# Edge softmax of a graph layer: picking one of fifty columns by mask and sum, or by an added term and a maximum

## What was changed

In the first stage the transposes of the high parts (`src_hi`) go. In their place two rows per edge are written to memory in bf16: h, the high part minus 25, and h(h+1). In `edge_softmax` a fourth matmul per tile adds -2^100 (k - h)^2, where k is the column's number minus 25. It is the product of four rows (two constant ones, h and h(h+1)) with four rows of `push` (two bf16 parts of -2^100 k^2, then 2^100 (2k + 1), then -2^100). The column of the edge's own group gets zero and every other one a large negative number. VectorE then takes one maximum over the 50 columns, straight from PSUM. The masks of GpSimd and ScalarE, the multiply and the sum go. GpSimd issues its 50 scatters in a row, ScalarE issues two small DMAs per unit (the two rows), the broadcasts have four buffers and not two, and VectorE fills the `far` and `push` tiles ahead of the loop. The core of the diff:

```diff
+                ch.inc(dve.tensor_copy(wb[:, 0, :], wi[:, :]))
                 ch.inc(dve.memset(zero[:, :], 0.0))
                 ch.link(dve.tensor_scalar(si[:, :], si[:, :], 7, None, ALU.arith_shift_right))
                 ch.link(dve.tensor_copy(hi[:, :], si[:, :]))
+                ch.link(dve.tensor_scalar(hi[:, :], hi[:, :], float(MID), None, ALU.subtract))
+                ch.inc(dve.tensor_copy(wb[:, 1, :], hi[:, :]))
+                ch.link(dve.scalar_tensor_tensor(out=wb[:, 2, :], in0=hi[:, :], scalar=1.0, in1=hi[:, :], op0=ALU.add, op1=ALU.mult))
...
-                for j in range(JT):
-                    dve.wait_ge(s_hi, j + 1)
-                    dve.tensor_copy(T["src_hi"][:, j:COLS:JT], pt[:, :]).then_inc(s_hr, 1)
...
-                pe.wait_ge(s_kz, 1)
-                to_tiles(pe, s_hi, s_hr, 0, pt, ident, hi)
-                pe.wait_ge(s_hr, JT)
+                pe.wait_ge(s_tiles, 1)
...
-            bcs = t1("l_lo", [P, 2, UA * P], BF16)
+            bcs = t1("l_lo", [P, SLOTS, UA * P], BF16)
+            far = t1("l_far", [P, SLOTS, UA * P], BF16)
             pick = t1("l_pick", [P, 2, UA * P], BF16)
             own = t1("l_own", [P, 1])
-            mask = t1("l_mask", [P, 2, UA, K])
-            one = t1("l_one", [P, 1])
-            picked = t1("l_picked", [P, 2, UA, H, K])
+            at_k, sq_k, back_k = t1("l_at", [P, K]), t1("l_sq", [P, K]), t1("l_sqb", [P, K])
+            whole_k, rest_k = t1("l_whole_k", [P, K], BF16), t1("l_rest_k", [P, K], BF16)
+            push = t1("l_push", [P, H, K], BF16)
...
                 def _(pool):
...
-                    for part in range(5):
-
-                        for k in range(NT // 5 * part, NT // 5 * (part + 1)):
-                            pool.indirect_dma_start(er_dram, bass.IndirectOffsetOnAxis(ap=T["first_edge"][:, k:k + 1], axis=0),
-                                                    elr[:, k, er_col:er_col + H], None, bounds_check=P * COLS - 1,
-                                                    oob_is_err=False).then_inc(s_er, 16)
-                        with pool.Fori(10 * part, min(10 * part + 10, AIT)) as i:
-                            for u in range(2):
-
-                                gated(pool, "pool", s_rd, i * 2 + (u + 1))
-                                at = T["src_hi"][:, bass.ds(i * (2 * UA) + u * UA, UA)]
-                                pool.tensor_tensor(mask[:, u, :, :], numbers, bcast(at, K), ALU.subtract).then_inc(s_diff, 1)
+                    for k in range(NT):
+                        pool.indirect_dma_start(er_dram, bass.IndirectOffsetOnAxis(ap=T["first_edge"][:, k:k + 1], axis=0),
+                                                elr[:, k, er_col:er_col + H], None, bounds_check=P * COLS - 1,
+                                                oob_is_err=False).then_inc(s_er, 16)
...
+                    def load_far(first, n, r):
+                        gated(act, "act", s_mm, first + (n + 1))
+                        for a in range(2):
+                            row = D["far"][a][bass.ds(first * (UA * P) + n * UA * P, UA * P)]
+                            act.dma_start(far[64 + 32 * a:65 + 32 * a, r, :], row.rearrange("(a e) -> a e", a=1)).then_inc(s_far[r], 16)
+
                     act.dma_start(D["terms"].rearrange("(k p) c -> p k c", p=P), elr[:, :, :]).then_inc(s_tab, 16)
-                    act.wait_ge(s_one, 1)
-                    with act.Fori(0, AIT) as i:
-                        for u in range(2):
-
-                            gated(act, "act", s_diff, i * 2 + (u + 1))
-                            act.activation(mask[:, u, :, :], mask[:, u, :, :], ACT.Square).then_inc(s_sq, 1)
-                            act.wait_ge(s_sq, i * 2 + (u + 1))
-                            act.activation(mask[:, u, :, :], mask[:, u, :, :], ACT.Relu, bias=one[:, :], scale=-1.0).then_inc(s_mask, 1)
+                    act.wait_ge(s_rows, 3)
+                    with act.Fori(0, rounds) as i:
+                        for r in range(SLOTS):
+                            load_far(i * SLOTS, r, r)
...
+                    with sp.Fori(0, rounds) as i:
+                        for r in range(SLOTS):
+
+                            gated(sp, "sp", s_pk, i * SLOTS + (r + 1))
+                            row = D["src_lo"][bass.ds(i * (SLOTS * UA * P) + r * UA * P, UA * P)]
+                            sp.dma_start(bcs[:, r, :], row.partition_broadcast(P)).then_inc(s_lo[r], 16)
...
-                    with pe.Fori(0, AIT) as i:
-                        for u in range(2):
-                            pe.wait_ge(s_pk, i * 2 + (2 + u + 1))
-
-                            gated(pe, "pe", s_rd, i * 2 + (u + 1))
-                            for q in range(UA):
-                                for part in range(3):
-                                    mm = pe.matmul(banks[u][:, q, 0:H * K], pick[:, u, q * P:(q + 1) * P],
-                                                   parts[:, part, :], start=part == 0, stop=part == 2)
-                            mm.then_inc(s_mm, 1)
+                    def unit(first, n, r, landed):
+
+                        gated(pe, "pe", s_far[r], landed + 32)
+                        gated(pe, "pe", s_rd, first + (n + 1))
+                        pe.wait_ge(s_pk, first + (SLOTS + n + 1))
+                        for q in range(UA):
+                            edges = slice(q * P, (q + 1) * P)
+                            pe.matmul(banks[n % 2][:, q, 0:H * K], far[:, r, edges], push[:, :, :].rearrange("p h k -> p (h k)"),
+                                      start=True, stop=False)
+                            for part in range(3):
+                                mm = pe.matmul(banks[n % 2][:, q, 0:H * K], pick[:, n % 2, edges], parts[:, part, :],
+                                               start=False, stop=part == 2)
+                        mm.then_inc(s_mm, 1)
+
+                    pe.sem_inc(s_mm, SLOTS)
+                    pe.wait_ge(s_push, 1)
+                    with pe.Fori(0, rounds) as i:
+                        for r in range(SLOTS):
+                            unit(i * SLOTS, r, r, i * 32)
...
-                    dve.memset(one[:, :], 1.0).then_inc(s_one, 1)
+                    dve.memset(far[:, :, :], 0.0).then_inc(s_rows, 1)
+                    dve.wait_ge(s_rows, 1)
+                    for row in (0, 32):
+                        dve.memset(far[row:row + 1, :, :], 1.0).then_inc(s_rows, 1)
                     for h in range(H):
                         ch.inc(dve.tensor_copy(whole[:, h, :], elr[:, :, h]))
+                    ch.inc(dve.memset(push[:, :, :], 0.0))
+                    ch.inc(dve.memset(val[:, UNITS * UA:ETP, :], 0.0))
+                    ch.inc(dve.tensor_scalar(at_k[:, :], iota[:, 0:K], float(MID), None, ALU.subtract))
                     ch.link(dve.tensor_copy(own[:, :], T["node"][:, 0:1]))
+                    dve.sem_inc(s_rd, 2)
+                    dve.sem_inc(s_pk, SLOTS)
...
-                    with dve.Fori(0, AIT) as i:
-                        ch.enter(i, 4)
-                        for u in range(2):
-                            m = mask[:, u, :, :]
-                            gated(dve, "dve", s_mask, i * 2 + (u + 1))
-                            dve.wait_ge(s_mm, i * 2 + (u + 1))
-                            ch.inc(dve.tensor_tensor(
-                                picked[:, u, :, :, :], banks[u][:, :, 0:H * K].rearrange("p t (h k) -> p t h k", h=H),
-                                bass.AP(m.tensor, m.offset, [list(m.ap[0]), [K, UA], [0, H], [1, K]]), ALU.mult))
-                            ch.wait()
-                            dve.sem_inc(s_rd, 1)
-                            one_hot(u, i * 16 + 32)
-                            ch.inc(dve.tensor_reduce(val[:, bass.ds(i * (2 * UA) + u * UA, UA), :],
-                                                     picked[:, u, :, :, :], AX_X, ALU.add))
-                        ch.leave(AIT)
+
+                    ch.link(dve.tensor_tensor(sq_k[:, :], at_k[:, :], at_k[:, :], ALU.mult))
+                    ch.link(dve.tensor_scalar(sq_k[:, :], sq_k[:, :], -FAR, None, ALU.mult))
+                    ch.link(dve.tensor_copy(whole_k[:, :], sq_k[:, :]))
+                    ch.link(dve.tensor_copy(back_k[:, :], whole_k[:, :]))
+                    ch.inc(dve.tensor_tensor(rest_k[:, :], sq_k[:, :], back_k[:, :], ALU.subtract))
+                    ch.link(dve.tensor_scalar(at_k[:, :], at_k[:, :], 2.0 * FAR, FAR, ALU.mult, ALU.add))
+                    for h in range(H):
+                        ch.inc(dve.tensor_copy(push[0:1, h, :], whole_k[0:1, :]))
+                        ch.inc(dve.tensor_copy(push[32:33, h, :], rest_k[32:33, :]))
+                        ch.inc(dve.tensor_copy(push[64:65, h, :], at_k[64:65, :]))
+                        ch.inc(dve.memset(push[96:97, h, :], -FAR))
                     ch.wait()
+                    dve.sem_inc(s_push, 1)
+
```

(104 more changed lines are left out.)

2 lines of the change are left out of this document (removed).

## The program it belongs to

```python
z = (x @ W).reshape(num_nodes, heads, d)
el = jnp.einsum('nhd,hd->nh', z, a_l)
er = jnp.einsum('nhd,hd->nh', z, a_r)
e = el[src] + er[dst]
e = jnp.where(e > 0, e, NEG_SLOPE * e)
m = jax.ops.segment_max(e, dst, num_segments=num_nodes)
ex = jnp.exp(e - m[dst])
...
h = gat_layer(node_feats, W1, al1, ar1, b1, src, dst, N)      # layer a, 2 heads
h = jax.nn.relu(h.reshape(N, HEADS * HID))
out = gat_layer(h, W2, al2, ar2, b2, src, dst, N)             # layer b, 1 head
```

## The kernel as it stood

| | before |
|---|---|
| time, median of 3 runs | 6943.73 us (6932.7 to 6944.03) |
| profiled execution: its time, its span | 6937.22 us, 6935.5 us |
| layer a, a stretch of the loop (330 to 440 us) | PE busy 67.31, DVE 97.53, ACT 42.45, POOL 56.05 of 110 us; granted clock 0.79; DMA share 0.32, 110 GB/s |
| layer b, a stretch of the loop (3400 to 3500 us) | PE busy 56.36, DVE 78.19, ACT 53.04, POOL 72.67 of 100 us; granted clock 0.67; DMA share 0.49, 162 GB/s |
| layer a, before its loop (200 to 228 us) | PE busy 4.89, DVE 2.84, ACT 6.24, POOL 12.86 of 28 us |

### Its profile

The page is one execution under the profiler, slowest core; times in us unless marked ns, Lnnn a source line. Parts: engine busy times, 40 slices in busy tenths (PEclk is TensorE's granted clock), DMA queues, the critical chain, the costliest instruction groups (busy, mean ns, idle before and its releaser), DMA issues. The chain is left out here.

```text
span 6935.5 us, 136817 instructions
## 1 busy us (share of the span) xinstructions
PE 5434.1 (78%) x31788; PEld 4303.1 (62%) x31788; DVE 3833.3 (55%) x7200; ACT 3075.5 (44%) x7368; POOL 3707.9 (53%) x3773
## 2 busy tenths in 40 slices
PE   4566288888888888886555888888888885999999
PEld 2455166666666666663544566666666654888888
DVE  5689656555555555555776665566566554222222
ACT  4233144444444444443553555555555552333333
POOL 3554366666666666662765777777777770000000
PEclk8778577777777777768667999999999987999999
DMA  5333133333333333333442333343333332000000
GB/s 195 90 111 119 43 95 99 92 97 98 95 97 96 97 97 95 97 96 65 161 147 86 114 114 114 113 115 114 113 115 114 113 112 83 6 6 6 6 6 5
DMA packets 292084, 630.93 MB, mean 91 GB/s; under 512 B 80543, under 2 KB 159146, under 8 KB 291915
## 3 DMA queue, kind: packets, MB, share of 16 engines
q0 software_dynamic: 162080, 431.46, 21.9%
q1 hardware_dynamic: 116698, 196.26, 8.6%
q10 hardware_dynamic: 13264, 2.76, 0.6%
HBM read 582.80 MB, written 47.42 MB: 91 GB/s over the span
## 5 line engine op out<-in xcount | busy, mean ns | idle before, releaser
L856 POOL DMA_INDIRECT g_row<-ztab,g_idx x1616 | 1540.4, 953 | 658.4 <-issue 481.0
L856 POOL DMA_INDIRECT w_row<-ztab,w_idx x1616 | 1535.4, 950 | 486.2 <-issue 430.6
L1002 PE MATMUL g_ps<-g_scaled,g_onehot 128*128 128x258 f32 x3232 | 1492.7, 555 | 356.7 <-DVE acc L1087 238.0
L1292 PE MATMUL w_ps<-w_scaled,w_onehot 128*128 128x257 f32 x3232 | 1122.9, 440 | 354.5 <-ACT w_scaled L1224 236.1
L1224 ACT ACTIVATE w_scaled<-w_row,ex 128x256 f32<-128x256 f32 x1616 | 815.3, 509 | 885.8 <-DMA w_row<-ztab,w_idx 882.9
L1087 DVE TENSOR_TENSOR acc<-acc,g_ps 128x258 f32 x1616 | 683.1, 423 | 935.1 <-PE g_ps L1002 808.8
L1368 DVE TENSOR_TENSOR acc<-acc,w_ps 128x257 f32 x1616 | 681.9, 422 | 766.3 <-PE w_ps L1292 692.9
L948 ACT ACTIVATE g_scaled<-g_row,ex 128x128 f32<-128x128 f32 x3232 | 985.8, 389 | 124.1 <-DMA g_row<-ztab,g_idx 95.9
L1002 PEld LDWEIGHTS g_ps<-g_scaled,g_onehot 128*128 128x128 f32 x3232 | 667.9, 255 | 515.8 <-ACT g_scaled L948 349.1
L1292 PEld LDWEIGHTS w_ps<-w_scaled,w_onehot 128*128 128x128 f32 x3232 | 528.3, 202 | 682.6 <-ACT w_scaled L1224 541.8
L1008 PEld LDWEIGHTS g_pK<-g_v,g_KF 128*128 128x128 f32 x3178 | 772.4, 270 | 198.0 <-issue 58.8
(11 more groups left out here) (376 smaller groups left out, 6836.4 us busy)
## 6 DMA issues: line engine op xcount, KB each, us to landing
l_loa<-src_lo_d SPq DMA_DIRECT2D x100, 512.0 KB
l_lob<-src_lo_d SPq DMA_DIRECT2D x100, 512.0 KB
g_row<-ztab,g_idx POOLq DMA_INDIRECT x1616, 2.8
w_row<-ztab,w_idx POOLq DMA_INDIRECT x1616, 2.8
xtab<-acc SPq DMA_DIRECT2D x1, 6400.0 KB, 28.2
ztab<-zs SPq DMA_DIRECT2D x50, 128.0 KB, 1.7
g_x<-xtab SPq DMA_DIRECT2D x50, 128.0 KB
ztab<-z_zs SPq DMA_DIRECT2D x50, 128.0 KB, 1.7
```

Source lines behind the costliest of these rows:

```text
L856: pool.indirect_dma_start(G[n][:, :], None, ztab, bass.IndirectOffsetOnAxis(ap=idx[:, slot, first + n:first + n + 1], axis=0)).then_inc(s_ ...
L1002: pe.matmul(ps[n % NB][:, :], OH[:, m, :], GS[:, m, :], start=True, stop=True).then_inc(s_mm, 1)
L1292: pe.matmul(ps[n % NB][:, :], OH[:, m, :], GS[:, m, :], start=True, stop=True).then_inc(s_mm, 1)
```

## A guess before measuring

VectorE was taken to bound the edge-softmax loops, sharing the bound with GpSimd's masks in layer b. 6944 - 130 (layer a) - 106 (layer b) + 20 (fills) - 8 (dropped transposes) = 6720 us, range 6660 to 6800.

## On the chip

Change in run time: -4.6%.

The changed kernel takes 6619.86 us (median of 4 runs, 6604.08 to 6625.46) against 6940.06 us before (also 4 runs): a ratio of 0.9536, 95% interval 0.9517 to 0.9556, so 320 us less. The forecast was 6720 us with a range of 6660 to 6800. The profiled execution took 6625.46 us with a span of 6623.6 us.

A forecast was written before the change was run, and what follows sets the result against it.

The forecast's parts named there:

- VectorE bounds layer a, GpSimd's masks share the bound in layer b: Edge-softmax loops before: VectorE busy 97.53 of 110 us in layer a, sharing the bound with GpSimd's masks in layer b.
- One maximum takes as long as the sum: Both edge-softmax loops: VectorE's one maximum from PSUM was taken at the sum's 1.81 and 0.98 us per unit.
- TensorE becomes the bound in layer a: Changed loops: 64 matmuls at 3.1 and 1.85 us bound layer a; both engines about even in layer b.
- With some loss I take 3.4 and 2.15 us per unit: Changed loops: expected time per unit in layers a and b, above TensorE's 3.1 and 1.85 us at full clock.
- the 333 and 211 us of the sum: Changed loops of layers a and b: 98 units at 3.4 and 2.15 us, saving 130 and 106 us.
- the forecast's 244 GB/s and 0.74: Broadcasts of 512 KB in 2.15 us: expected rate and DMA share, near enough to the limit to cost some waits.
- 463 and 317 us: Edge-softmax loops before, layers a and b: the lengths from which 333 and 211 us were subtracted.
- The granted clock rises: TensorE in the two loops: clock expected to rise from 0.79 and 0.67, where it idled 40%; experts had 0.95.
- the forecast's milder miss: Both loops: clock stays at half, 5.1 and 2.9 us per unit, leaving the time near 6950 us.
- The fills and the first stage: VectorE's fills ahead of each loop add about 10 us per layer; transposes dropped from the first stage give back about 8.
- The strongest way to a slower kernel: Both loops: row loads land late behind broadcasts, units over 5.2 us, 1019 us against 780, 7190 in all; slower 0.03.

## Review

### Why the forecast named the right bounds and too small a gain

**The main cause.** VectorE bounded the edge-softmax loops with two passes over PSUM-sized data per unit, a multiply and a sum, and the change leaves one. Putting a second pass back into the changed kernel (the maximum done twice) raised it from 6619.86 to 6808.76 us, with 116.4 us of it in layer a's loop and 56.3 us in layer b's, 173 of the 316 us that the two loops had lost. The loops of all kernels but one, from the first matmul to the first transpose behind the loop:

| | layer a, us | layer b, us | kernel, us |
|---|---|---|---|
| before | 469.5 | 326.3 | 6940.06 |
| before, masks worked out once | 437.8 | 280.4 | 6851.85 |
| the same, no wait for VectorE's own multiply | 408.8 | 279.1 | 6838.63 |
| changed, maximum twice | 407.2 | 245.0 | 6808.76 |
| changed, two broadcast buffers | 291.3 | 267.8 | 6705.83 |
| changed | 290.8 | 188.7 | 6619.86 |
| changed, without the added matmul | 252.5 | 175.7 | 6585.23 |

In layer a the steps add up: 31.7 us for the masks, 29.0 us for VectorE's wait for its own multiply and 116.4 us for the second pass make 177.1 of 178.7 us. In layer b the masks are 45.9 us, the second pass is 56.3 us, and the 35.4 us between them (280.4 to 245.0) belong to the wait and to the broadcast buffers, which no run takes apart. The pass there is worth that much only with four buffers: between the two kernels with two buffers, one with two passes and one with a single pass, lie 11 us (279.1 and 267.8).

**"VectorE bounds layer a, GpSimd's masks share the bound in layer b": right.** With the masks worked out once, the old kernel gained 31.7 us in layer a and 45.9 us in layer b, 78 us of 316. VectorE had waited 31.2 and 45.3 us for masks there.

**"One maximum takes as long as the sum": right.** It took 1.82 and 0.99 us against 1.81 and 0.98 us. The Trainium skill (VectorE: DVE Perf Modes, Rules for kernel authors) says to expect the slowest rate of a reduction and to cut the number of operations. The trace agrees, with 1600 elements of the maximum in 1.82 us where the one-hot's 2048 took 0.74 us, and with the 173 us of the one pass.

**"TensorE becomes the bound in layer a": right.** Without the added matmul layer a's loop falls from 290.8 to 252.5 us. In layer b, where the two engines were to be about even, it falls by 13.0 us, and a stretch of 100 us there shows TensorE busy for 91.59 us and VectorE for 86.87 us.

**"With some loss I take 3.4 and 2.15 us per unit": this is the step that failed.** The changed loops take 2.97 and 1.93 us per unit, ends included (290.8 and 188.7 us over 98), 42 and 22 us less than the 333 and 211 us of the sum. That is 64 of the 100 us by which the forecast was off. About half of the error in layer a was in the scaling: a burst of 48 matmuls took 2.32 us, and a third more made 3.1. But matmuls start 45 ns apart, and the last one's record lasts 0.21 us, so about 0.16 us of the burst come once and do not grow with the number. A unit of 64 repeats every 2.88 us. The rest in layer a, and all of it in layer b, was the loss, for which no row stood (0.3 us per unit in each layer): the granted clock was 1.00, and VectorE waited 0.4 and 1.5 us in all for broadcasts, though these moved 281 GB/s in layer b at a DMA share of 0.82, more than the forecast's 244 GB/s and 0.74. Even the added matmul costs little, 35 us of the kernel, since without it VectorE is the bound in layer a at 2.5 us per unit.

**"463 and 317 us" as what the loops take now: too short.** These ran to the last matmul. Behind it VectorE still had its last units to do; to the next stage's first transpose the loops took 469.5 and 326.3 us, 16 us more in all.

**What the forecast did not see** were two waits. The old VectorE program waited for its own multiply before it went on to the one-hot, which reads nothing of it. Without that wait, with the masks worked out once, layer a fell from 437.8 to 408.8 us. In layer b the same edit changed little (280.4 to 279.1 us), since VectorE waited there for broadcasts, which had two buffers: 27.3 us behind the first one, where it had been 18.6 us. With two buffers in the changed kernel layer b takes 267.8 and not 188.7 us. The change took both waits away, and the forecast had put neither into its sum. The four buffers are worth 79 us in the changed kernel; this overlaps with the 56.3 us of the pass in layer b and does not add to it.

**"The granted clock rises": right, though the reason given was too narrow.** The forecast tied it to TensorE no longer idling. With the maximum twice and no added matmul it was 1.00 in layer a as well, with TensorE busy only 63.04 of 110 us at 4.12 us per unit. In the old kernel with the masks once it was 0.80 with the same 48 matmuls at 4.40 us (74.89 us busy), and taking out VectorE's wait for its own multiply, which brought that loop to 4.12 us, brought the clock to 1.00 (61.39 us busy). What sets the level was not settled. The clock that stays at half, the forecast's milder miss, did not come, but the start of layer a shows what it costs: at 0.50 (1.2 GHz) from 227 to 231 us and 0.97 from 231 to 240 us, the first unit took 5.1 us from its first matmul (227.49) to the maximum behind it (232.58), the second 2.88 us.

**The fills and the first stage.** The forecast had 20 us more for VectorE's fills ahead of the two loops and 8 us less for the transposes dropped from the first stage. Measured were 9.7 us more ahead of layer b and 1 us less for the first stage and layer a's start together, near 9 us against 12.

**The strongest way to a slower kernel**, small row loads landing late, did not come: the trace shows no wait of TensorE for them in either loop of the changed kernel. TensorE waited for them only with the added matmul gone, 6.7 us in layer b.

### What to carry to other kernels

When a change takes an engine's pass out of a loop, work out the new rhythm of each engine from start to start of its instructions, not from the length of a burst scaled up, and add a loss only where a row shows one. Look too at the waits that an engine has for its own results: an instruction that does not read the result can go in between (here 29 us of layer a's loop). And a rhythm that gets shorter needs its transfers started earlier; check the time from the release of a buffer to its next filling against the new rhythm times the number of buffers.

### What the runs showed of the hardware that was not expected

- A wait of VectorE for its own multiply cost 0.28 us per unit: 4.40 us with it and 4.12 us without, with the same three instructions, in layer a of the old kernel with the masks once. Unheld, each starts about 0.08 us before the end of the one ahead of it; the one-hot held by the wait starts 0.14 to 0.24 us behind the end of the multiply. The Trainium skill (VectorE: DVE Perf Modes, The DRAIN you can't avoid) tells of chained copies that took the same time with a semaphore after each and with one after the last; the measurement here differs, and it decides.
- A broadcast of 512 KB took 5.20 us from its buffer's release to its landing, with another ahead of it, in the changed kernel with two broadcast buffers. By the fit in the Trainium skill (SBUF — State Buffer, The DMA setup-cost knee) an estimate for one such transfer alone is 3.2 us; no run here shows one alone, and the trace's 5.20 us is the figure that set the rhythm.
- A fill of one partition cost more than one of all 128. VectorE's timeline of the changed kernel ahead of layer a:

```profile
199.49 3.47 DVE L665 MEMSET l_fara<- 128x4096 uint32 x1 [10.33 <-PEq L83]
204.72 6.88 DVE L668 MEMSET l_fara<- 1x8192 bf16 x1 [1.76 <-issue]
213.37 6.88 DVE L668 MEMSET l_fara<- 1x8192 bf16 x1 [1.76 <-issue]
```

  The fill of 128 partitions with zeros goes as 4096 words of 32 bits and takes 3.47 us; each fill of a single partition with 8192 bf16 ones takes 6.88 us. Both write 16 KB into each partition that they touch, and both come to 0.84 to 0.85 ns per element of a partition. In these fills the number of elements in a partition set the time, and neither the bytes nor the number of partitions did.
